# Moving the sum of the adjacency tiles, the degree chain and the selection's residual into the experts' block

**Profiler page.** The page is one execution under the profiler, slowest core; times in us unless marked ns, Lnnn a source line. Parts: engine busy times, 40 slices in busy tenths (PEclk is TensorE's granted clock), DMA queues, the critical chain, the costliest instruction groups (busy, mean ns, idle before and its releaser), DMA issues. The chain is left out here.

```text
span 1136.1 us, 13121 instructions
## 1 busy us (share of the span) xinstructions
PE 803.7 (71%) x3451; PEld 570.5 (50%) x3452; DVE 578.4 (51%) x1326; ACT 217.7 (19%) x470; POOL 471.0 (41%) x429
## 2 busy tenths in 40 slices
PE   3434476613777777876778799188999799369994
PEld 2433365512555545554666344044766477269971
DVE  7864444414888887874755322443233337722222
ACT  3341212101222232222332000012111133111110
POOL 1777777766787777773800300401200003400000
PEclk9755555555998998898555999689999999679997
DMA  9222223325555555531901596320800303666502
GB/s 231 80 104 99 106 104 109 111 101 153 158 138 138 139 145 139 141 82 52 370 1 31 135 297 243 104 92 31 303 1 1 149 1 108 190 222 245 183 11 90
DMA packets 75776, 145.99 MB, mean 129 GB/s; under 512 B 17765, under 2 KB 43223, under 8 KB 72541
## 3 DMA queue, kind: packets, MB, share of 16 engines
q1 hardware_dynamic: 47289, 81.93, 22.4%
q0 software_dynamic: 22656, 44.21, 12.8%
q10 hardware_dynamic: 5748, 18.96, 5.0%
HBM read 94.97 MB, written 50.04 MB: 128 GB/s over the span
## 5 line engine op out<-in xcount | busy, mean ns | idle before, releaser
L184 POOL DMA_INDIRECT work<-hv_dram,we x176 | 204.6, 1163 | 62.2 <-issue 53.3
L178 POOL DMA_INDIRECT rec_dram<-we,posI x168 | 170.9, 1018 | 77.5 <-issue 43.0
L501 PE MATMUL PS<-we 128*125 128x500 bf16 x528 | 134.6, 366 | 71.7 <-DVE we L423 46.4
L505 PE MATMUL PS<-we 128*125 128x257 f32 x352 | 116.7, 416 | 24.8 <-DVE we L436 22.9
L501 PEld LDWEIGHTS PS<-we 128*125 128x125 bf16 x528 | 77.1, 148 | 113.7 <-DVE we L423 48.5
L470 PE MATMUL PS<-work 128*128 128x128 f32 x336 | 75.7, 406 | 57.2 <-DVE work L318 47.0
L470 PEld LDWEIGHTS PS<-work 128*128 128x128 f32 x336 | 70.2, 310 | 68.6 <-DVE work L318 54.5
L423 DVE TENSOR_SCALAR we<-iota_h,we 128x1250 bf16<-128x1250 f16 x176 | 94.2, 597 | 0.0
L505 PEld LDWEIGHTS PS<-we 128*125 128x125 f32 x352 | 57.5, 205 | 47.4 <-issue 31.5
L994 PE MATMUL PS<-we,sw_xbT 128*96 128x512 f32 x128 | 59.5, 610 | 0.1
L324 DVE TENSOR_TENSOR work<-PS,b2r 128x512 f32<-128x512 f32 x42 | 28.7, 684 | 57.3 <-PE PS L470 57.0
(11 more groups left out here) (363 smaller groups left out, 1420.3 us busy)
## 6 DMA issues: line engine op xcount, KB each, us to landing
we<-rec_dram SPq DMA_DIRECT2D x176, 130.0 KB, 2.2
we<-expert_w_d SPq DMA_DIRECT2D x16, 1024.0 KB, 13.0
xb<-zt SPq DMA_DIRECT2D x1, 9216.0 KB, 26.8
A<-xb SPq DMA_DIRECT2D x36, 256.0 KB, 2.9
mix_w<-w_d ACTq DMA_DIRECT2D x4, 2048.0 KB, 7.6
w1a<-w_d SPq DMA_DIRECT2D x1, 4096.0 KB, 12.3
A<-w_d SPq DMA_DIRECT2D x1, 4096.0 KB, 14.9
xb<-zt SPq DMA_DIRECT2D x1, 3072.0 KB, 10.9
```

The source lines that it names most:

```text
L178: pool.indirect_dma_start(out=rec_dram, out_offset=bass.IndirectOffsetOnAxis(ap=posI[:, k:k + 1], axis=0), in_=pl[:, g % 4, j, :], in_offs ...
L184: pool.indirect_dma_start(out=G[:, g % RG, j, :], out_offset=None, in_=hv_dram, in_offset=bass.IndirectOffsetOnAxis(ap=rec[:, g % RG, j, R ...
L501: pe.matmul(PS[0:TN, q3, 0:n3], oB[:, g % 4, j, 0:TN], oD[:, g % 2, j, 500 * q3:500 * q3 + n3], start=False, stop=True, skip_group_check=True)
L505: pe.matmul(PS[0:TN, 2, 250:507], oF[:, g % 4, j, :], M[:, g % 2, j, :], start=False, stop=True, skip_group_check=True).then_inc(S["agg_mm ...
```

**Starting point.**

- median of 3 runs: 1143.54 us (1133.01 to 1143.61)
- profiled execution, its own time: 1137.81 us
- span of its profile: 1136.1 us
- TensorE busy: 803.7 us (71%)
- VectorE busy: 578.4 us (51%)
- GpSimd busy: 471.0 us (41%)
- block of `update_atoms`: about 535.6 to 580.6 us
- nine additions of the adjacency tiles on GpSimd: 539.8 to 564.2 us
- first block of `switch`: about 612.1 to 647.3 us
- experts, first product to last eviction: 651.7 to 714.2 us
- gathers issued by GpSimd: 717.2 to 732.8 us

**Reference program.**

```python
# second layer: switch
routes = jnp.argmax(probs, axis=-1)
buf = jnp.zeros((E, capacity, D), dtype=xf.dtype).at[routes, pos].set(xf)
y = jnp.einsum('ecd,efd->ecf', buf, expert_w) + expert_b[:, None, :]
gathered = y[routes, jnp.minimum(pos, capacity - 1)]
out = jnp.where(keep[:, None], gathered, xf) * route_probs[:, None]
...
# third layer: graph convolution, its degree
deg = jnp.zeros((n,), x.dtype).at[dst].add(1.0)
dis = jax.lax.rsqrt(jnp.maximum(deg, 1.0))
norm = dis[src] * dis[dst]
msg = h[src] * norm[:, None]
out = jax.ops.segment_sum(msg, dst, num_segments=n)
```

**Modification.** The nine additions into `asum` leave `update_atoms` and become GpSimd's first work in the experts' block. The degree products of TensorE leave the first block of `switch` and stand behind the last expert (in bank 4 of PSUM in place of bank 2), and VectorE's degree chain and ScalarE's square root follow there. The evictions of the row selection with their residuals leave the first block too: VectorE does one of the three in each of the first three experts, ahead of the expert's own eviction, through a tile `near` of their own in place of `asum`. The products of the selection itself stay.

```diff
--- before.py
+++ after.py
@@ -575,9 +575,6 @@
                 for t in range(NT):
                     step.mark(pool.tensor_tensor(A[:, t, t * TN:(t + 1) * TN], A[:, t, t * TN:(t + 1) * TN], P["ident"][0:TN, 0:TN], ALU.add))
                 step.wait()
-                step(pool.tensor_tensor(P["asum"][0:TN, :], A[:, 0, :], A[:, 1, :], ALU.add))
-                for t in range(2, NT):
-                    step(pool.tensor_tensor(P["asum"][0:TN, :], P["asum"][0:TN, :], A[:, t, :], ALU.add))
 
             @block.vector
             def _(dve):
@@ -818,7 +815,7 @@
 
 
 
-    with Stage(nc, P, "sw", "deg deg_mm sq sq_ok sel_mm dve rev_ok oh_ok cum_mm sub_ok exp_ok to_ok eb_in xT xT_ok y_mm y_ok g_ok") as st:
+    with Stage(nc, P, "sw", "deg deg_mm sq sq_ok sel_mm near_ok asum dve rev_ok oh_ok cum_mm sub_ok exp_ok to_ok eb_in xT xT_ok y_mm y_ok g_ok") as st:
         S = st.S
         S["sent"] = st.kept_sem("sent")
         ein = [st.sem(f"ein{r}") for r in range(4)]
@@ -827,7 +824,7 @@
         gin = [st.kept_sem(f"gin{r}") for r in range(NT)]
         rev, oh, cand, cum = st.sb("rev", [TN, NT, NX]), st.sb("oh", [TN, NT, NX]), st.sb("cand", [TN, NT, NX]), st.sb("cum", [TN, NT + 1, NX])
         mx, ms, prob, pos, rt, keep, t0, t1 = [st.sb(n, [TN, NT]) for n in "mx ms prob pos rt keep t0 t1".split()]
-        dg, dr, near = st.sb("dg", [TN, NT]), st.sb("dr", [TN, NT]), P["asum"].bitcast(F32R)
+        dg, dr, near = st.sb("dg", [TN, NT]), st.sb("dr", [TN, NT]), st.sb("near", [NS, 500], F32R)
         tok, toi, fri = st.sb("tok", [TN, NT]), st.sb("toi", [TN, NT], I32), st.sb("fri", [TN, NT], I32)
         ebr = st.sb("ebr", [ROWS, 4, D])
         xbs, xbT, ybs = XH[0:ROWS, :, :], st.sb("xbT", [128, 2, KC * ROWS]), st.sb("ybs", [ROWS, 4, D])
@@ -882,28 +879,10 @@
                     step.mark(dve.scalar_tensor_tensor(out=X[:, t, :], in0=XH[:, t, :], scalar=t1[:, t:t + 1], in1=X[:, t, :], op0=ALU.mult, op1=ALU.add))
                 step.wait()
 
-                step = Steps(dve, S["deg"])
-                dve.wait_ge(S["deg_mm"], 1)
-                step(dve.tensor_scalar(dg[:, :], PS[0:TN, 2, 0:NT], 1.0, None, ALU.max))
-                dve.sem_inc(S["sq"], 1)
-                dve.wait_ge(S["sq_ok"], 1)
-                step(dve.reciprocal(dis[:, :], dis[:, :]))
-                step(dve.tensor_tensor(dr[:, :], dis[:, :], dis[:, :], ALU.mult))
-                step(dve.tensor_tensor(dr[:, :], dr[:, :], dg[:, :], ALU.mult))
-                step(dve.tensor_scalar(dr[:, :], dr[:, :], -0.5, 1.5, ALU.mult, ALU.add))
-                step(dve.tensor_tensor(dis[:, :], dis[:, :], dr[:, :], ALU.mult))
-                dve.wait_ge(S["sel_mm"], 1)
-                for q, n in enumerate((500, 500, 250)):
-                    at = slice(500 * q, 500 * q + n)
-                    step(dve.tensor_copy(near[0:NS, at], PS[0:NS, 5 + q, 0:n]))
-                    step.mark(dve.tensor_tensor(rx[:, at], PS[0:NS, 5 + q, 0:n], near[0:NS, at].bitcast(F32), ALU.subtract))
-
             @block.scalar
             def _(act):
                 act.wait_ge(S["sub_ok"], 1)
                 act.activation(cand[:, :, :], cand[:, :, :], ACT.Exp).then_inc(S["exp_ok"], 1)
-                act.wait_ge(S["sq"], 1)
-                act.activation(dis[:, :], dg[:, :], ACT.Sqrt).then_inc(S["sq_ok"], 1)
 
             @block.tensor
             def _(pe):
@@ -911,9 +890,6 @@
                 o = oh[:, :, :].rearrange("p t e -> p (t e)")
                 pe.matmul(PS[0:TN, 0, 0:NT * NX], P["before"][0:TN, 0:TN], o, start=True, stop=True)
                 pe.matmul(PS[0:TN, 1, 0:NT * NX], P["ones"][0:TN, 0:TN], o, start=True, stop=True).then_inc(S["cum_mm"], 1)
-                for t in range(NT):
-                    ins = pe.matmul(PS[0:TN, 2, t:t + 1], P["asum"][0:TN, t * TN:(t + 1) * TN], P["ones"][0:TN, 0:1], start=True, stop=True)
-                ins.then_inc(S["deg_mm"], 1)
                 for q, n in enumerate((500, 500, 250)):
                     for t in range(NT):
                         ins = pe.matmul(PS[0:NS, 5 + q, 0:n], P["sel"][:, t, :].bitcast(F32), A[:, t, 500 * q:500 * q + n], start=(t == 0), stop=(t == NT - 1))
@@ -943,6 +919,8 @@
                         load(e + NT)
                     act.wait_ge(S["y_ok"], e + 1)
                     act.dma_start(yb[e * ROWS:(e + 1) * ROWS, :], ybs[:, e % 4, :]).then_inc(yout[e % 4], 16)
+                act.wait_ge(S["sq"], 1)
+                act.activation(dis[:, :], dg[:, :], ACT.Sqrt).then_inc(S["sq_ok"], 1)
 
             @block.vector
             def _(dve):
@@ -950,15 +928,38 @@
                     dve.wait_ge(S["xT"], e + 1)
                     dve.tensor_copy(xbT[:, e % 2, :], PS[:, e % 2, 0:KC * ROWS]).then_inc(S["xT_ok"], 1)
 
+                def residual(q, n):
+                    step = Steps(dve, S["near_ok"])
+                    step.n = 2 * q
+                    dve.wait_ge(S["sel_mm"], 1)
+                    at = slice(500 * q, 500 * q + n)
+                    step(dve.tensor_copy(near[:, 0:n], PS[0:NS, 5 + q, 0:n]))
+                    step(dve.tensor_tensor(rx[:, at], PS[0:NS, 5 + q, 0:n], near[:, 0:n].bitcast(F32), ALU.subtract))
+
+                def degree():
+                    step = Steps(dve, S["deg"])
+                    dve.wait_ge(S["deg_mm"], 1)
+                    step(dve.tensor_scalar(dg[:, :], PS[0:TN, 4, 0:NT], 1.0, None, ALU.max))
+                    dve.sem_inc(S["sq"], 1)
+                    dve.wait_ge(S["sq_ok"], 1)
+                    step(dve.reciprocal(dis[:, :], dis[:, :]))
+                    step(dve.tensor_tensor(dr[:, :], dis[:, :], dis[:, :], ALU.mult))
+                    step(dve.tensor_tensor(dr[:, :], dr[:, :], dg[:, :], ALU.mult))
+                    step(dve.tensor_scalar(dr[:, :], dr[:, :], -0.5, 1.5, ALU.mult, ALU.add))
+                    step(dve.tensor_tensor(dis[:, :], dis[:, :], dr[:, :], ALU.mult))
+
                 turned(0)
                 for e in range(NX):
                     if e < NX - 1:
                         turned(e + 1)
+                    if e < 3:
+                        residual(e, (500, 500, 250)[e])
                     dve.wait_ge(S["y_mm"], e + 1)
                     dve.wait_ge(ein[e % 4], 16 * (e // 4 + 1))
                     if e >= 4:
                         dve.wait_ge(yout[e % 4], 16 * (e // 4))
                     dve.tensor_tensor(ybs[:, e % 4, :], PS[0:ROWS, 2 + e % 2, :], ebr[:, e % 4, :], ALU.add).then_inc(S["y_ok"], 1)
+                degree()
                 step = Steps(dve, S["g_ok"])
                 for t in range(NT):
                     dve.wait_ge(gin[t], 16)
@@ -971,6 +972,10 @@
 
             @block.gpsimd
             def _(pool):
+                step = Steps(pool, S["asum"])
+                step(pool.tensor_tensor(P["asum"][0:TN, :], A[:, 0, :], A[:, 1, :], ALU.add))
+                for t in range(2, NT):
+                    step(pool.tensor_tensor(P["asum"][0:TN, :], P["asum"][0:TN, :], A[:, t, :], ALU.add))
                 for r in range(4):
                     pool.wait_ge(yout[r], 16 * (NX // 4))
                 for t in range(NT):
@@ -993,6 +998,10 @@
                     for c in range(KC):
                         ins = pe.matmul(PS[0:ROWS, 2 + e % 2, :], xbT[:, e % 2, c * ROWS:(c + 1) * ROWS], we[:, e % RW, c, :], start=(c == 0), stop=(c == KC - 1))
                     ins.then_inc(S["y_mm"], 1)
+                pe.wait_ge(S["asum"], NT - 1)
+                for t in range(NT):
+                    ins = pe.matmul(PS[0:TN, 4, t:t + 1], P["asum"][0:TN, t * TN:(t + 1) * TN], P["ones"][0:TN, 0:1], start=True, stop=True)
+                ins.then_inc(S["deg_mm"], 1)
 
 
 def lift(nc, P, X, PS, w, dis, hs, hx, loads, w_in):
```

**Predicted.** TensorE's wait for VectorE's hidden layer was taken to bound the update, the scatters' landing the experts' opening after the change; 6.0 + 3.0 = 9 us off 1143.5 gives 1134.5, leaned to 1133.5 us, range 1122 to 1140.

**Outcome.** Faster: a run takes 0.69% less time than it did.

The kernel takes 1132.74 us (median of 20 runs, 1126.67 to 1140.14) where the kernel before, in 20 runs, takes 1142.04 us (1133.01 to 1145.6). The ratio is 0.9931, 95% interval 0.9914 to 0.9948: 0.7% faster, 7.9 us, between 5.9 and 9.8 us (the two medians lie 9.3 us apart). The profiled executions differ by less, 1136.1 and 1133.6 us of span, because the edge phase, whose code did not change, ended at 535.6 us in the one and at 542.1 us in the other. So the two traces are compared here block by block.

The account below looks back on a forecast made before the run.

Parts of the forecast that it names:

- 6.0 us in the update: Atoms' update: with GpSimd's sum gone, TensorE's idle 6.0 us waiting for VectorE's hidden layer goes.
- 3.0 us at the opening of the experts' block: End of the switch's first block: the experts' block opens about 3 us earlier, 644.3 in place of 647.3, not 7.7.
- the landing of the last scatter: Switch's first block: last scatter issued at 637.3, a median one takes 5.6 us, so it lands at 643 or somewhat later.
- What was moved did land in slack: Experts' block: sum (some 24 us) stretches nothing, residual pairs fit 2.6 us waits, degree work ends inside the 8.78 us gather wait.
- The road to a slower kernel: Experts' block: sum stretches evictions some 1 us on each of seven experts, degree chain overruns the gather by 5 us: 1146.5 us.

**Why the prediction was right.**

It forecast 1133.5 us within 1122 to 1140 and a gain of 9 us in two terms, 6.0 us in the update and 3.0 us at the opening of the experts' block; the kernel takes 1132.74 us, 0.9931 of before. Block by block the traces give 9.25 us. The sum comes out closer than its parts: the update gave 0.35 us more than its term, the opening 0.8 us less, and 0.7 us came from the experts' block, where nothing was forecast. That these nearly cancel is luck.

**The main cause: GpSimd's additions stretched VectorE in the update.** The forecast was that the idle 6.0 us of TensorE, ahead of a product that waits for VectorE's hidden layer, goes with the sum. The update's block fell from 45.22 to 38.87 us, 6.35 us, and this is the larger part of the measured gain. With nothing but the additions taken out of the kernel before, the block took 38.90 us and the kernel 0.9959 of its time (interval 0.9932 to 0.9986); with GpSimd filling the same tile for the same 24 us, without reading, it took 39.20 us. So what costs is that GpSimd adds out of SBUF beside VectorE instructions with two SBUF inputs. The update's timeline before the change shows how; GpSimd's lines are those marked POOL, VectorE's those marked DVE:

```profile
555.95 2.42 POOL L580 TENSOR_TENSOR asum<-asum,A 125x1250 f32<-125x1250 f32 x1
556.14 2.25 DVE L618 TENSOR_TENSOR upd_rank<-upd_rank 125x10 f32<-125x10 f32 x1
558.42 0.17 DVE L619 TENSOR_TENSOR upd_rank<-upd_rank,upd_many 125x10 f32<-125x10 f32 x1
558.44 2.83 POOL L580 TENSOR_TENSOR asum<-asum,A 125x1250 f32<-125x1250 f32 x1
558.62 3.35 DVE L621 TENSOR_TENSOR sel<-upd_order,upd_rank 125x660 fp32r<-125x660 f32 x1
```

The first of VectorE's instructions starts inside an addition and ends with it, at 558.39 beside 558.37. The second, of the same size, starts in the gap between two additions, 558.37 to 558.44, and takes 0.17 us. The comparison starts inside the next addition, which ends at 561.27, and ends 0.7 us behind it. So an instruction that is caught is not slowed in proportion to its size; it waits for the end of the addition in flight. In this way two instructions of `sel`, the comparison and one of the hidden layer took 2.05, 2.25, 3.35 and 1.79 us nearly in a row, 9.4 us in place of some 1.5, and the idle stretch of TensorE lies behind them.

TensorE's idle time in the block fell by 5.97 us (8.61 to 2.64), as forecast. The 0.35 us by which the term was short are in TensorE's busy time, which the profile gives as 36.61 us before and 36.23 after; why is open.

The Trainium skill, "SBUF — State Buffer", section "Who interferes with whom", states this as a rule: "A DVE instruction with two SBUF inputs contends with a GpSimd instruction that reads SBUF, not with one that only writes it". Traces and the run with the fills agree in both halves: 3352 ns for the comparison beside the additions, 846 beside the fills and 846 beside nothing. The same page of the Trainium skill, section "Summary: rules for kernel authors", says that the second one to issue blocks until the first has ended; the ends at 558.39 beside 558.37 us agree.

Only a part of the stretch was worth anything. VectorE's busy time in the block fell by 10.3 us, the block by 6.35; the rest had been hidden in VectorE's waits, which grew from 9.3 to 12.5 us for TensorE and from 2.9 to 3.8 us for ScalarE.

**The opening of the experts' block: right mechanism, the term too large by 0.8 us.** The forecast was that of the 7.7 us taken from TensorE (4.2) and VectorE (3.5) only some 3 us count, because the block waits for the scatters to land. It opened 33.10 us after its start in place of 35.29, 2.2 us earlier. With sum and degree moved but the residual left in place it took 33.16 us, with the residual moved alone 32.56 us: either part brings all that there is, and the other adds nothing. In all three the block opened 1.6 us after the scatters' last bytes, with the engines done before that; with both parts left in place it opened 0.3 us after VectorE's last eviction. The mis-sized step is the landing of the last scatter: it was put at 643 or a little later with the opening at 644.3; the bytes ran out at 643.6 and the block opened at 645.27. TensorE was put at 639.5 for its end and ended at 638.0, which changed nothing.

How much this term brings also hangs on TensorE's clock in the kernel before. There the evictions waited for the selection's products, and the granted clock rose from 0.50, the lower of its two levels, 1.2 GHz, to 1.00 only 5.3 us after the first of them. In the trace with the residual moved alone, the same products in the same place had the rise after 3.0 us and ended 1.1 us sooner in the block. With that rise the block before would have taken about 34.2 us and the term would have been 1.1 us, an estimate from these two traces.

**What was moved did land in slack.** Beside the additions the experts' evictions take 686 ns, as before (687 ns), for they read PSUM and one tensor of SBUF; the residual pairs of 1.35 us ran while VectorE waited for TensorE, which kept its 3.77 us for each expert. From the first transposes to the last eviction, less half of the time at the lower clock, the experts take 61.4 us in all six traces, with the sum and the residual beside them or not (table below). The degree products were forecast at 2 to 4 us and took 2.24; the chain was forecast at about 2 us and, with ScalarE's table load (1.28 us) overlapping the products, ended at 714.47 us, 5.9 us ahead of the first gathered tile. The road to a slower kernel, evictions stretched by the moved sum and a late degree chain, did not open.

**Not forecast:** the experts' block became 0.7 us shorter. From the first transposes TensorE's granted clock stood at 0.50 for 5.7 us before the change and for 3.7 us after it. The 2.0 us fewer at half speed are worth half as much, 1.0 us; the first transposes came 0.35 us later after the opening, which takes back a part. That the earlier rise comes of the change isn't shown: it came after 3.7 and 4.4 us in the two kernels with the sum beside the experts, and after 5.1 to 6.5 us in the four others.

**What to carry to other kernels.**

When an engine off the critical path does long elementwise work with reads of SBUF, look at the mean duration of VectorE's lines beside it: if those with two SBUF inputs take several times what their shape needs and those with a PSUM input don't, move the work beside a stage in which VectorE evicts PSUM. Ahead of a block's end, find the wait that ends last, here scatters whose last bytes move 1.6 us before the opening, and count from shortened engines only what reaches down to it: 7.7 us taken away were worth 2.2. Where a stage with unchanged code varies by more than the change brings (here the end of the edge phase, 535.6 to 543.4 us in six traces), compare block by block.

**What the runs showed of the hardware that was not expected.**

TensorE's clock rises at different times in the same code, and each microsecond at the lower level costs half a microsecond. Two stretches in six traces show it. In the switch's first block the rise is counted from the first of the selection's products with 500 columns, in the experts' block from the first transposes; at both points the clock stood at 0.50. All numbers are microseconds.

| kernel | selection: rise after | selection's length | experts: rise after | first transposes to last eviction |
|---|---|---|---|---|
| before | 5.29 | 23.80 | 5.68 | 64.20 |
| sum left out | 5.95 | 24.13 | 5.08 | 63.91 |
| fills in place of the sum | 5.30 | 23.80 | 5.83 | 64.27 |
| residual moved alone | 3.04 | 22.68 | 6.45 | 64.58 |
| sum and degree moved | 2.92 | 22.61 | 4.40 | 63.56 |
| after | 2.14 | 22.22 | 3.72 | 63.22 |

Take half of the time to the rise from the length, and 21.15 us are left of the selection and 61.36 us of the experts, in each of the six within 0.01 us. In the first four kernels TensorE's work up to the end of the selection is the same, and the rise still came after 3.0 to 6.0 us. Where TensorE bounds the block this is paid: the first block took 35.29 us before the change and 35.62 us with the sum left out, half of the 0.66 us between their rises. Where the scatters bound it, as after the change, it costs nothing.

The Trainium skill, "TensorE: Matmul & The Clock Gate", section "What's actually happening", says that the point of the rise varies by plus or minus 500 ns, with the moment at which the first product falls. That it varies these traces bear out; the 2.9 us between the earliest and the latest rise of those first four kernels are more, and here the measurement decides.
